# Reordered loads, splits and products in a four-layer residual kernel, and another bank for one value product

## What was changed

It moves instructions and changes two destinations; what is computed stays the same.

- Front: the table `fixed` is loaded from ScalarE's queue instead of ahead of `small` on SyncE's; SyncE holds the first attention weights until the gather of `a0` has arrived; 24 warm-up transposes instead of 12 follow the first transposes of `x`.
- First group of layer 1: its value product goes to `po`, which no output product has used yet, and so no longer waits for `pq`; VectorE does two of the norm sums, then the low parts of the first two probability chunks, then the rest and the rotation.
- Last group of both layers: the output product of head 3 of the group before moves behind the value products; the last group's output goes to `roped` instead of `oT`.
- Layer 3: VectorE splits chunks 2 and 3 of the second group's weights after the first rotation, and those of the third group's weights inside the first step; in the later steps ScalarE makes the high parts of chunks 0 and 1 right after the exponentials, and GpSimd makes the low part of chunk 0 first in the step; 4 warm-up transposes instead of 12 precede the steps.

```diff
@@ -336,6 +336,10 @@
             r = recip[:, first:end].rearrange("p (h o) -> p h o", o=1).to_broadcast([P, end - first, KEYS])
             return ops.tensor_tensor(p, p, r, ALU.mult)
+        def o_of(g):
+            return roped[:, 0:QW] if g == G - 1 else oT[:]
         def kv_of(g, at, width):
             lo = (g % GPG) * KVW + at
@@ -381,11 +385,12 @@
                         sp.dma_start(b3[at:at + RANK3, g % 2, lo:hi].bitcast(F32),
                                      part[g * RANK3:(g + 1) * RANK3, lo:hi]).then_inc(b3_placed[g % 2], 16)
-            sp.dma_start(fixed[:], d["fixed"]).then_inc(fixed_in, 16)
             sp.dma_start(small[:], d["small"]).then_inc(small_in, 16)
             load_in(W0_AT)
             sp.dma_start(b_dense[RANK0:RANK0 + 1, 0:DM], d["bias"]).then_inc(bias_in, 16)
             sp.dma_start(norm_w[:], d["norms"].to_broadcast([P, 4, HALF])).then_inc(norms_in, 16)
+            sp.wait_ge(D0.a_in, 16)
             load_in(WQKV1_AT)
             load_in(WQKV1_AT + 1)
             sp.dma_start(b_dense[0:RANK2, 0:DM], d["b2"]).then_inc(D2.b_in, 16)
@@ -609,7 +614,7 @@
                     for h in heads:
                         pe.wait_ge(*out_arrived(m, h))
                         for bank, lo, hi in banks:
-                            last = nc.tensor.matmul(bank, oT[:, h * HD:(h + 1) * HD], w_out[:, m % OUT_GROUPS, h, lo:hi],
+                            last = nc.tensor.matmul(bank, o_of(g)[:, h * HD:(h + 1) * HD], w_out[:, m % OUT_GROUPS, h, lo:hi],
                                                     start=(g == 0 and h == 0), stop=(g == G - 1 and h == HG - 1))
                         last.then_inc(A.out_done, 1)
@@ -622,14 +627,15 @@
                 def times_v(g, c, chunks):
                     if c == 0:
-                        if cached:
+                        if cached and g > 0:
                             pe.wait_ge(A.q_sb, min(g + 2, G))
                             pe.wait_ge(A.rope_a, min(g + 3, G + 1))
+                        if cached:
                             pe.wait_ge(A.vc_lo, g + 1)
                         pe.wait_ge(A.v_lo, g + 1)
                     pe.wait_ge(A.p_lo, chunks * g + c + 1)
-                    three(o_ps, v[:, g % 2, c if cached else CC], pT[:, c % 3], c == 0, c == chunks - 1)\
+                    three(po[:] if cached and g == 0 else o_ps, v[:, g % 2, c if cached else CC], pT[:, c % 3], c == 0, c == chunks - 1)\
                         .then_inc(A.pv_done, 1)
                 def step1(g):
@@ -662,7 +668,7 @@
                         pe.wait_ge(A.kv_sb, g + 2)
                         pe.wait_ge(A.v_hi, g + 2)
                     flip_p(g, 1)
-                    if g >= 1:
+                    if g >= 1 and not last:
                         project_out(g - 1, [3])
                     flip_p(g, 2)
                     times_v(g, 0, NCH)
@@ -676,6 +682,8 @@
                         flip_k(g + 1)
                     times_v(g, 3, NCH)
                     times_v(g, 4, NCH)
+                    if last:
+                        project_out(g - 1, [3])
                 def step3(g):
                     last = g == G - 1
@@ -698,8 +706,10 @@
                         if g > 0:
                             flip_k(g + 1)
                     if g > 0:
-                        project_out(g - 1, [2, 3])
+                        project_out(g - 1, [2] if last else [2, 3])
                     times_v(g, 0, 1)
+                    if last:
+                        project_out(g - 1, [3])
                     if g == 0:
                         flip_k(g + 1)
@@ -714,7 +724,7 @@
                     keep_warm(6)
                 flip_q(0)
                 flip_k(0)
-                keep_warm(12)
+                keep_warm(12 if cached else 4)
                 for g in range(G):
                     (step1 if cached else step3)(g)
@@ -724,7 +734,7 @@
             keep_warm(14)
             pe.wait_ge(x_in, 16)
             flip_x(None)
-            keep_warm(12)
+            keep_warm(24)
             dense0()
             attention(A1, True)
             flip_x(A1.x_added)
@@ -851,7 +861,7 @@
                     in_hi(act, copy, g + 4, 2)
                 act.wait_ge(A1.pv_done, NCH * g + NCH)
-                copy(oT[:], o_ps1).then_inc(A1.o_sb, 1)
+                copy(o_of(g), po[:] if g == 0 else o_ps1).then_inc(A1.o_sb, 1)
             def split_b3():
                 act.wait_ge(b3_in, 16)
@@ -861,18 +871,17 @@
                 last = g == G - 1
                 for h in range(HG):
                     exp(A3, g, h, S)
+                if 0 < g < G - 2:
+                    for c in range(2):
+                        in_hi(act, copy, WQKV3_AT + g + 2, c)
                 if not last:
                     take_q(A3, g + 1)
                 if g == 0:
                     p_hi(A3, g, 0, 1)
                 if not last:
                     take_kv(A3, g + 1)
-                if 0 < g < G - 2:
-                    in_hi(act, copy, WQKV3_AT + g + 2, 0)
                 if g > 0:
                     p_hi(A3, g, 0, 1)
-                if 0 < g < G - 2:
-                    in_hi(act, copy, WQKV3_AT + g + 2, 1)
                 if not last:
                     take_flipped_q(A3, g + 1, qT3[:])
                     take_flipped_k(A3, g + 1, kT3[:], kT_ps3)
@@ -881,8 +890,9 @@
                     in_hi(act, copy, WQKV3_AT + g + 3, 2)
                     in_hi(act, copy, WQKV3_AT + g + 3, 3)
                 act.wait_ge(A3.pv_done, g + 1)
-                copy(oT[:], o_ps3).then_inc(A3.o_sb, 1)
+                copy(o_of(g), o_ps3).then_inc(A3.o_sb, 1)
+            act.dma_start(fixed[:], d["fixed"]).then_inc(fixed_in, 16)
             act.dma_start(x[:], d["x"]).then_inc(x_in, 16)
             act.dma_start(freqs[:], d["freqs"].to_broadcast([P, 2, HALF])).then_inc(const_in, 16)
             flip_whole(1)
@@ -1054,10 +1064,10 @@
                 return vec.tensor_tensor(view(dst, lo), view(whole, src),
                                          table[:, :, lo:hi].to_broadcast([P, n, hi - lo]), ALU.mult)
-            def norm_sums(g):
+            def norm_sums(g, heads=range(HG + 1)):
                 dve.wait_ge(A1.q_sb, g + 1)
-                for h in range(HG + 1):
+                for h in heads:
                     if h == HG:
                         dve.wait_ge(A1.kv_sb, g + 1)
                     head = qkv[:, h * HD:(h + 1) * HD]
@@ -1153,14 +1163,18 @@
                 vec.reciprocal(recip[:, 2:HG], denom[:, 2:HG]).then_inc(A1.recip_done, 1)
                 dve.wait_ge(A1.recip_done, 2 * g + 2)
                 normalise(vec, 3 if last else 2, HG).then_inc(A1.norm_done, 1)
-                if not last:
+                if g == 0:
+                    norm_sums(g + 1, range(2))
+                    for c in range(2):
+                        p_lo(A1, g, c, NCH)
+                    norm_sums(g + 1, range(2, HG + 1))
+                    rope1(g + 1)
+                    rope_sum1(g + 1)
+                elif not last:
                     norm_sums(g + 1)
-                if not last:
                     rope1(g + 1)
-                for c in range(NCH):
+                for c in range(2 if g == 0 else 0, NCH):
                     p_lo(A1, g, c, NCH)
-                    if g == 0 and c == 0:
-                        rope_sum1(g + 1)
                     if c == 4 and not last:
                         q_lo(g + 1)
                     if not last and c == 2:
@@ -1178,6 +1192,8 @@
                         out=probs[:, h, 0:S], in0=sc[0][:, h * S:(h + 1) * S], in1=mask3[:], scale=-SCALE,
                         scalar=FMAX, op0=ALU.add, op1=ALU.min, accum_out=neg_max[:, h:h + 1])\
                        .then_inc(A3.masked, 1)
+                if g == 0:
+                    in_lo(dve, vec, WQKV3_AT + 2, 2)
                 dve.wait_ge(A3.exp_done, HG * g + HG)
                 vec.reciprocal(recip[:], denom[:]).then_inc(A3.recip_done, 1)
                 dve.wait_ge(A3.recip_done, g + 1)
@@ -1186,6 +1202,7 @@
                                   ALU.mult).then_inc(A3.norm_done, 1)
                 if g == 0:
                     rope3(g + 1, lambda: p_lo(A3, g, 0, 1))
+                    in_lo(dve, vec, WQKV3_AT + 2, 3)
                 elif not last:
                     rope3(g + 1)
                 if 0 < g < G - 2:
@@ -1234,14 +1251,12 @@
                 at = slice(m * BLOCK, (m + 1) * BLOCK)
                 vec.tensor_tensor(low3[2 * BLOCK:STACK, m], low3_ps[at], low3_hi_q_kv[at].bitcast(F32),
                                   ALU.subtract).then_inc(low3_lo, 1)
-            in_lo(dve, vec, WQKV3_AT + 1, 2)
             dve.wait_ge(mask3_made, 3)
             dve.wait_ge(tables_made, 2)
             rope3(0)
-            in_lo(dve, vec, WQKV3_AT + 1, 3)
             for c in range(2, CH):
-                in_lo(dve, vec, WQKV3_AT + 2, c)
+                in_lo(dve, vec, WQKV3_AT + 1, c)
             for g in range(G):
```

(5 more changed lines are left out.)

## The program it belongs to

```python
x = x + dense0(x)      # x W^T + bias + scale * (x A^T) B^T
x = x + attention1(x)  # q, k: rmsnorm, rope; keys = cache + new; softmax(q k^T / sqrt(128)) v; Wo
x = x + dense2(x)      # x W^T + 0.5 * (x A) B^T
x = x + attention3(x)  # wq, wk, wv, wo each with an adapter of rank 16; rope; causal softmax
```

## Baseline

| what | value |
|---|---|
| median of 3 runs | 298.53 us (296.94 to 315.33) |
| the profiled execution's own time | 296.83 us |
| its span, slowest core (of 287.9 to 293.8) | 293.8 us |
| granted TensorE clock, slowest core / die 0 / die 1 | 0.973 / 0.991 / 0.989 |
| TensorE matmuls busy | 267.3 us, 91% |
| VectorE, ScalarE, GpSimd busy | 66%, 60%, 59% |
| share of the chain that ended last | PE 64%, POOL 11%, DVE 7%, DMA 7%, ACT 6% |
| moved by DMA | 51.45 MB, mean 175 GB/s |

### Profiler output for the unedited kernel

The page is one execution under the profiler, slowest core; times in us unless marked ns, Lnnn a source line. Parts: engine busy times, 40 slices in busy tenths (PEclk is TensorE's granted clock), DMA queues, the critical chain, the costliest instruction groups (busy, mean ns, idle before and its releaser), DMA issues.

```text
span 293.8 us, 4398 instructions; the slowest of 8 cores (287.9 to 293.8 us)
## 1 busy us (share of the span) xinstructions
PE 267.3 (91%) x1443; PEld 211.5 (72%) x1443; DVE 193.7 (66%) x461; ACT 177.4 (60%) x384; POOL 172.4 (59%) x191
## 2 busy tenths in 40 slices
PE   6499877999999999999999898987899999999974
PEld 6256745978969688796977663666697787787853
DVE  2613868488787887878878664698485775775422
ACT  4213196787878878787785655375675765854420
POOL 3723647649598594976949526277174764855200
PEclk9959996999999999999999999999999999999998
DMA  4969976680935819264291931495907787976001
GB/s 104 326 197 199 328 183 181 154 278 2 276 153 151 281 47 291 92 153 156 64 324 16 259 147 27 118 320 185 352 18 166 264 288 172 313 197 185 1 0 36
DMA packets 23960, 51.45 MB, mean 175 GB/s; under 512 B 3841, under 2 KB 4753, under 8 KB 23938
## 3 DMA queue, kind: packets, MB, share of 16 engines
q1 hardware_dynamic: 22034, 45.74, 53.3%
q0 software_dynamic: 1616, 5.11, 5.1%
q10 hardware_dynamic: 288, 0.33, 0.4%
HBM read 49.73 MB, written 0.26 MB: 170 GB/s over the span
## 4 chain that ended last, share of the span: by engine, by line
PE 64%; POOL 11%; DVE 7%; DMA 7%; ACT 6%; issue 2%; SPq 1%; ACTq 0%; DVEq 0%
PE po L612 10%; POOL w_in_lo L316 9%; PE sc L591 7%; PE tp L424 6%; PE pq L470 4%; PE pq L478 4%; PE sc L424 4%; PE pq L329 4%; ACT probs L798 3%; PE pq L471 3%; PE pq L331 3%; PE pq L330 3%; DMA a<-in_a,rows 3%; DMA w_in_st<-in_wqkv 3%; PE tp L478 2%; PE tp L471 2%
## 5 line engine op out<-in xcount | busy, mean ns | idle before, releaser
L316 POOL TENSOR_TENSOR w_in_lo<-w_in_st,w_in_hi 128x768 fp32r<-128x768 f32 (+1 forms) x30 | 61.5, 2069 | 4.7 <-ACT w_in_hi L748 4.7
L612 PE MATMUL po<-w_out,oT 128*128 128x512 f32 (+1 forms) x128 | 49.7, 491 | 1.4 <-ACT oT L748 1.4
L748 ACT ACTIVATE w_in_hi<-w_in_st 128x768 fp32r<-128x768 f32 (+1 forms) x58 | 46.1, 827 | 5.4 <-DMA w_in_st<-in_wqkv 5.3
L798 ACT ACTIVATE probs<-probs,neg_max 128x640 f32<-128x640 f32 (+1 forms) x64 | 38.7, 607 | 10.9 <-DVE neg_max L1132 6.0
L316 DVE TENSOR_TENSOR w_in_lo<-w_in_st,w_in_hi 128x768 fp32r<-128x768 f32 (+1 forms) x30 | 36.7, 1233 | 2.0 <-issue 2.0
L748 ACT ACTIVATE pT_hi<-tp 128x512 fp32r<-128x512 f32 x40 | 23.0, 597 | 23.3 <-PE tp L424 23.0
L949 DVE TENSOR_TENSOR pT_lo<-tp,pT_hi 128x512 fp32r<-128x512 f32 x40 | 26.9, 688 | 12.8 <-ACT pT_hi L748 12.5
L1132 DVE CUSTOM_DVE_ANT_0 probs<-sc,mask,rstd 128x640 f32<-128x640 f32 x32 | 27.4, 881 | 5.1 <-PE sc L591 4.9
L1302 POOL TENSOR_TENSOR rope_b<-qkv,sin 128x64 f32<-128x64 f32 (+1 forms) x24 | 12.6, 538 | 30.9 <-ACT qkv L748 30.9
L612 PEld LDWEIGHTS po<-w_out,oT 128*128 128x128 f32 x128 | 22.0, 190 | 11.5 <-issue 8.1
L424 PEld LDWEIGHTS tp<-ident,probs 128*128 128x128 f32 x160 | 19.9, 145 | 14.1 <-ACT probs L748 4.2
(11 more groups left out here) (205 smaller groups left out, 643.8 us busy)
## 6 DMA issues: line engine op xcount, KB each, us to landing
w_in_st<-in_wqkv SPq DMA_DIRECT2D x64, 384.0 KB
w_out<-in_wo SPq DMA_DIRECT2D x64, 256.0 KB, 7.5
w_in_st<-in_w SPq DMA_DIRECT2D x8, 256.0 KB
b<-kv_st SPq DMA_DIRECT2D x24, 40.0 KB, 4.2
b<-kv_st SPq DMA_DIRECT2D x24, 8.0 KB, 4.3
x<-in_x ACTq DMA_DIRECT2D x1, 256.0 KB, 3.5
kv_st<-in_kv,rows POOLq DMA_INDIRECT x16, 7.2
out<-x SPq DMA_DIRECT2D x2, 128.0 KB, 1.8
```

Of the source, the lines that this page charges most:

```text
L316: ops.tensor_tensor(w_in.lo[:, n % 2, c, 0:w], w_in_st[:, slot, 0:w], w_in.hi[:, n % 2, c, 0:w].bitcast(F32), ALU.subtract)\
L612: last = nc.tensor.matmul(bank, oT[:, h * HD:(h + 1) * HD], w_out[:, m % OUT_GROUPS, h, lo:hi], start=(g == 0 and h == 0), stop=(g == G - ...
L748: return nc.scalar.activation(o, i, ACT.Copy, **kw)
L798: nc.scalar.activation(p, p, ACT.Exp, bias=neg_max[:, h:h + 1], scale=-1.0, accum_out=denom[:, h:h + 1]).then_inc(A.exp_done, 1)
```

## Forecast, written ahead of the run

Different things bound four places: the second projection's weights the front, waits and granted clock the first group, splits the last layer, waits the ends. Terms sum to about 10.8 us, counted as 9.5 us for neighbouring waits: 289 us, range 285 to 295 us.

## On the chip

The edit saved 1.3% of the run time.

The changed kernel took 291.82 us (median of 4 executions, 290.93 to 292.11). Its ratio to the kernel before is 0.9874, with a 95% interval from 0.9827 to 0.9921: about 3.7 us faster and within 2%, where 9.5 us had been forecast.

A forecast was written before the change was run, and what follows sets the result against it.

The forecast's parts named there:

- Front: Kernel start: starting the bias layer sooner, less what holding the first projection's load gives back, was counted to gain 1.5 us.
- the DMA time that stands idle from 14 to 22 us: Front: DMA share 0.67 from 14 to 22 us leaves a third of 8 us free, 2.6 us.
- the load of the second projection's weights: Front: claimed to bound the stretch, 7.88 us on the chain of waits, DMA engines 0.95 busy from 22 to 38 us.
- First group: First group: value product's wait for pT_lo mostly goes, 1.5 us, and half the loss from the granted clock, 1.7 us.
- the wait's 1.5 us: First group: most of the value product's 1.7 us wait for pT_lo goes, with the free bank and earlier split.
- the clock term: First group, 38 to 56 us: granted clock 0.81 loses 3.4 us; a shorter idle before it regains half, 1.7 us.
- Steps of layer 3: Last layer's steps: TensorE's 2.3 us of waits for GpSimd's split shrink as it starts earlier, 2.0 us gained.
- Start of layer 3: Last layer's start: three VectorE splits of 4.25 us leave the chain, one ahead, two into the first step; 2.5 us.
- the dropped warm-ups: Counted beside the ends' gain: less warm-up dropped, 0.3 us.
- Both ends: Output products put into waits fill 1.4 us before the last output products and some of the probabilities' wait; 1.3 us.

## Afterwards

### Why the prediction was wrong in size

The direction held, but the forecast gain of 9.5 us came to 3.7 us. That 291.82 us lies in the stated range of 285 to 295 us is partly luck: the ratio of 0.9874 puts the kernel before at about 295.5 us, 3 us below the 298.53 us that the forecast was taken from. The main cause: the front, counted as a gain of 1.5 us, is a loss. With the front of the kernel before put back into the changed kernel, the mean span of a core falls from 287.6 to 285.3 us; all the rest of the change is worth 5.4 us, and the front takes 2.3 us of it back.

- **Front (forecast 1.5 us gained; 2.3 ± 0.5 us lost).** The step that failed was to count the DMA time that stands idle from 14 to 22 us as won, and to take the hold of the first attention weights as a small price and the new order of the small loads as free. Both cost. The order: with `fixed` ahead of it on ScalarE's queue `x` lands late (its transposes start at 7.8 us on average instead of 4.7 us), and `freqs` behind it lands late too. TensorE then goes through 24 warm-ups (4.5 us on the slowest core), while ScalarE waits for the angles of the rotation before it makes its part of layer 0's sum; the sum comes 1.7 us later (18.6 us on average, 16.9 before). With `x` loaded ahead of `fixed` that table is the late one, the sum (16.2 us) still waits behind the sines, and the mean span of 287.2 us is no gain; 12 warm-ups instead of 24 changed nothing there (287.4 us). The new order and the warm-ups without the hold gave 288.7 us, 3.4 us worse than the old front. The hold: with the old order and the hold alone, layer 0's sum came at 13.7 us, 4.8 us sooner than in the changed kernel, but TensorE then waited for the held weights, and the first group's scores came at 34.3 us (32.7 in the changed kernel); the mean span was 286.8 us, 1.6 us worse than without the hold. The prediction's remark that the load of the second projection's weights bounds this stretch was right, but that load is issued only when the first query projection has freed its slots, and this projection needs both layer 0 and its own weights: the later of the two counts. It started at 22.9 us on average before, at 23.8 us in the changed kernel and at 24.4 us with the hold alone.
- **First group (forecast 3.2 us; 0.7 us in the trace, 1.7 ± 0.5 us when it was undone).** The value product does come sooner (its wait of 1.7 us falls to 0.6 us), but VectorE's list is the bound here, and the two low parts that now come first push back the next group's rotation (its sum starts 4.2 us after the first transposes of the probabilities instead of 3.1 us): where the granted clock stays at 1.00, first exponential to second group's scores takes 14.8 to 14.9 us either way. What is won is won on cores whose clock fell: before, four of eight took 16.4 to 16.9 us (clock 0.79 to 0.90 there), after, two took 15.5 us (0.78). So the step that failed is the wait's 1.5 us; the clock term, counted at 1.7 us, was real, and 0.7 us of it is seen in the trace.
- **Steps of layer 3 (forecast 2.0 us; 2.9 ± 0.6 us with this order alone in the kernel before).** Right in kind, too small. A wait of 0.47 us costs 0.7 us a step: the step went from 11.43 to 10.73 us, as the product behind the wait starts 0.86 us after the one ahead of it, where 0.23 us is the spacing without a wait, and the next one is spaced wider too. The five shorter steps give 3.4 us, and the step ahead of them is 0.3 us longer, since GpSimd's rotation now stands behind a split.
- **Start of layer 3 (forecast 2.5 us for the splits and 0.3 us for the dropped warm-ups; 0.9 us in all).** Nearly all of it is the warm-ups: on every core 12 of them stood for 1.31 us ahead of the first scores, and 4 stand for 0.53 us, with no wait in either; the splits are left with about 0.1 us. This is read from the traces, and neither part was undone by itself. The three splits of 4.25 us are gone from ahead of the masks, but the first step took them in. A split moved behind the masks takes 1.4 us, and VectorE's scaling of the probabilities behind it runs beside GpSimd's splits and takes 2.1 us instead of 0.7 us, so that the probabilities' transposes start 5.8 us after the scores, 5.6 us before. TensorE ahead of layer 3's first scores, before:

```profile
197.33 1.47 PE L424 MATMUL po<-ident 128*128 128x128 f32 x12
198.64 1.06 PE L597 MATMUL sc<-kT,qT 128*128 128x128 f32 x8
```

and after:

```profile
197.76 0.60 PE L429 MATMUL po<-ident 128*128 128x128 f32 x4
198.30 1.16 PE L602 MATMUL sc<-kT,qT 128*128 128x128 f32 x8
```

- **Both ends (forecast 1.3 us; nothing).** The output product of head 3 had filled the wait for the low part of the probabilities; moved back, it fills the wait for the copy of the output, and the first wait opens again. Layer 1 from the second group's scores to its end takes 126.5 us in both, and of the 3.5 us that the last stretch of layer 3 became shorter, the five steps give 3.4 us. This is read from the traces; the ends were not undone by themselves. The timeline of TensorE at the end of layer 1, before:

```profile
170.43 1.02 PE L612 MATMUL po<-w_out,oT 128*128 128x512 f32 x2
...
177.23 3.70 PE L612 MATMUL po<-w_out,oT 128*128 128x512 f32 x8 [0.69 <-ACT oT L748]
```

and after:

```profile
172.38 0.47 PE L329 MATMUL pq<-pT_hi,v_hi 128*128 128x512 f32 x1 [0.63 <-DVE pT_lo L959]
...
177.10 1.02 PE L617 MATMUL po<-w_out,oT 128*128 128x512 f32 x2
177.96 3.69 PE L617 MATMUL po<-w_out,roped 128*128 128x512 f32 x8
```

A wait of 0.69 us went and one of 0.63 us came.

### What to carry to other kernels

Where a load bounds a stretch, ask of each edit there first whether it makes that load later, and what the load itself waits for: layer 0 was 4.8 us sooner in one run, and the first scores behind it came 1.6 us later all the same, since the weights they need had been held. When loads change places, follow each of them to its last reader: here the table that had become late was waited for by an engine whose list also held a part of layer 0. A product moved into a wait leaves the wait that it filled until then, so count both before counting a gain. Order the work of an engine whose list is full by the reader that ends last; putting one reader's part first puts another's last.

### What the runs showed of the hardware

An operation of VectorE can be held up by GpSimd. In the first step of layer 3 of the changed kernel, VectorE's and GpSimd's timelines show (start in us, us):

```profile
201.94 2.10 DVE L1201 TENSOR_TENSOR probs<-probs,recip 128x512 f32<-128x512 f32 x1
```

```profile
199.06 4.43 POOL L316 TENSOR_TENSOR w_in_lo<-w_in_st,w_in_hi 128x768 fp32r<-128x768 f32 x2 [1.67 <-ACT w_in_hi L758]
```

The same scaling took 0.69 us in the kernel before, when GpSimd's two splits (198.65 to 203.06 us there) had ended ahead of it. Here it ends 0.55 us after GpSimd's second split. The Trainium skill, page "SBUF — State Buffer", section "Summary: rules for kernel authors", says that when VectorE has two inputs in SBUF while GpSimd reads SBUF, the second to be issued blocks until the first is done; the trace agrees, with 2.10 us against 0.69 us.

A small load is not quick beside a large one. `x` (256 KB), issued 0.44 us later than before on its own queue, took 6.9 us to land on core 7 instead of 3.3 us, when about 1.15 MB had been moved in all (43 GB/s over the first 4 us and 245 GB/s over the next 4). The Trainium skill, page "DMA: Bandwidth & Descriptors", section "Queues, rings and completion order", says that a DMA engine takes turns between the queues packet by packet; as an estimate from that rule, an equal share of the bytes would have brought `x` and `fixed` in after about half of those, so the trace does not show equal shares here, and no run settles why.

The same transpose does not always take the same time. The 24 warm-ups behind the late `x` took 4.3 to 5.1 us on the eight cores of the changed kernel (0.18 to 0.21 us each), the 12 of the kernel before 1.47 to 2.28 us (0.12 to 0.19 us each), and 24 behind an early `x` 3.01 us on one core (0.13 us each). The granted clock recorded for the first 14 us of the slow ones is 1.00, so the records do not show a fall there; why they differ is open.
